# Two token groups at once through a mixture of experts, and a contiguous read in a Fourier layer

## What was changed

Each expert stage m now handles one pair of experts for two groups of 512 tokens. Group 0 lies on partitions 0 to 63 and group 1 on partitions 64 to 127 of N1T, so the two first-layer matmuls use different row halves of TensorE. For group 1 the two experts of a pair are swapped, so the four 64 x 64 blocks of the second layer, without the zero blocks that were multiplied before, use four different quadrants. GpSimd sums the gated results of experts 0 to 3 into N1, VectorE those of 4 and 5, and the final layer norm runs over 512 columns at a time instead of 256. In the loop, forward columns read R in the order in which it lies, and the transposes of U read PSUM at a stride instead; ScalarE makes both copies into Zt, and VectorE takes a quarter of the copy into V.

```diff
--- before.py
+++ after.py
@@ -271,9 +271,9 @@
         VT, PR, PT, Y1 = [Hf[:, NT * i:NT * i + NT] for i in range(4)]
         N1, N1T, T0, T1 = [Ff[:, NT * i:NT * i + NT] for i in range(4)]
         RHS = QT
-        H1 = [KT[:, 512 * i:512 * i + 512] for i in range(3)]
-        H2 = [VT[:, 512 * i:512 * i + 512] for i in range(3)]
-        GP = PR[:, 0:1536]
+        H1 = [[KT[:, 1024 * k + 512 * i:1024 * k + 512 * i + 512] for i in range(2)] for k in range(2)]
+        H2 = [[VT[:, 1024 * k + 512 * i:1024 * k + 512 * i + 512] for i in range(2)] for k in range(2)]
+        GP = Hf[:, NT:NT + 3072]
         OUT = T0
         fo = sb("fo", 2, 2, 32)
         wb = sb("wb", 5, 128)
@@ -348,18 +349,21 @@
             sp.wait_ge(T["zero"], 1)
             for e in range(E):
                 r, q = slice(64 * (e % 2), 64 * (e % 2) + 64), 128 * (e // 2) + 64 * (e % 2)
-                sp.dma_start(ew2[r, q:q + 64], ew[r, 384 + 64 * (e // 2):448 + 64 * (e // 2)]).then_inc(T["t_load"], 16)
                 sp.dma_start(ew3[r, q:q + 64], ew[r, 576 + 64 * (e // 2):640 + 64 * (e // 2)]).then_inc(T["t_load"], 16)
+            for a in range(2):
+                for b in range(2):
+                    sp.dma_start(ew2[64 * a:64 * a + 64].rearrange("q (p b m) -> q b p m", b=2, m=64)[:, b],
+                                 ew[64 * b:64 * b + 64, 384:576].rearrange("q (p m) -> q p m", m=64)).then_inc(T["t_load"], 16)
             sp.wait_ge(pe_g, L * BP)
             sp.dma_start(ew1, ew[:, 0:384]).then_inc(T["t_load"], 16)
             od = out.rearrange("(h p i) x d -> p i x h d", p=2, i=2)
             ov = OUT.rearrange("p (h i d) -> p i h d", i=2, d=D)
-            for n in range(8):
-                i, j = n // 4, n % 4
-                sp.wait_ge(T["y_sb"], n + 1)
-                for p in range(2):
-                    sp.dma_start(od[p, i][:, 4 * j:4 * j + 4], ov[64 * p:64 * p + 64, i, 4 * j:4 * j + 4]).then_inc(stored, 16)
+            for j in range(4):
+                sp.wait_ge(T["y_sb"], j + 1)
+                for i in range(2):
+                    for p in range(2):
+                        sp.dma_start(od[p, i][:, 4 * j:4 * j + 4], ov[64 * p:64 * p + 64, i, 4 * j:4 * j + 4]).then_inc(stored, 16)
             sp.wait_ge(stored, 16 * 16)
@@ -444,8 +448,7 @@
                 if last:
                     pe.wait_ge(zt_last, 2 * (n - (L - 1) * BP) + 2)
                 else:
-                    pe.wait_ge(zt_act, n + 1)
-                    pe.wait_ge(zt_dve, n + 1)
+                    pe.wait_ge(zt_act, 2 * n + 2)
                 own_wait()
                 for j in range(8):
                     for b in range(2):
@@ -482,8 +485,8 @@
                         g = 2 * i + h
                         for j in range(2):
                             r = slice(64 * j, 64 * j + 64)
-                            a = mm(ps[32 * g:32 * g + 32, 6 + j, :].rearrange("p (w g x) -> p w g x", w=16, x=2), K("col_fwd")[r, :],
-                                   R[r, i, 16 * h:16 * h + 16].rearrange("p g w x -> p w g x"), start=True, stop=True)
+                            a = mm(ps[32 * g:32 * g + 32, 6 + j, :], K("col_fwd")[r, :],
+                                   R[r, i, 16 * h:16 * h + 16].rearrange("p g w x -> p (g w x)"), start=True, stop=True)
                 a.then_inc(pe_c, 1)
             def rows_fwd(n, final=False):
+            pe.wait_ge(T["t_load"], 16 * 11)
+            def experts_1(m):
+                j, p = m // 3, m % 3
+                if m:
+                    pe.wait_ge(T["l1_sb"], 2 * m)
+                for i in range(2):
+                    r = slice(64 * i, 64 * i + 64)
+                    mm(ps[:, i, :], ew1[r, 128 * p:128 * p + 128], N1T[r, 512 * j:512 * j + 512], start=True, stop=True).then_inc(T["l1_ps"], 1)
+            def experts_2(m):
+                p = m % 3
+                pe.wait_ge(T["l1_sb"], 2 * m + 2)
+                if m:
+                    pe.wait_ge(T["l2_sb"], 2 * m)
+                for i in range(2):
+                    for k in range(2):
+                        e = (k + i) % 2
+                        r = slice(64 * k, 64 * k + 64)
+                        a = mm(ps[64 * e:64 * e + 64, 2 + i, :], ew2[r, 128 * p + 64 * e:128 * p + 64 * e + 64], H1[m % 2][i][r, :], start=True, stop=True)
+                    a.then_inc(T["l2_ps"], 1)
+            def experts_3(m):
+                p = m % 3
+                for i in range(2):
+                    pe.wait_ge(T["l2_sb"], 2 * m + i + 1)
                     if m >= 2:
-                        pe.wait_ge(T["l1_sb"], m - 1)
-                    mm(ps[:, m % 2, :], ew1[r, 128 * p:128 * p + 128], N1T[r, 512 * j:512 * j + 512], start=True, stop=True).then_inc(T["l1_ps"], 1)
-            def experts_2(n):
-                for p in range(3):
-                    m = 3 * n + p
-                    pe.wait_ge(T["l1_sb"], m + 1)
-                    if m >= 2:
-                        pe.wait_ge(T["l2_sb"], m - 1)
-                    mm(ps[:, 2 + m % 2, :], ew2[:, 128 * p:128 * p + 128], H1[p], start=True, stop=True).then_inc(T["l2_ps"], 1)
-            def experts_3(n):
-                for p in range(3):
-                    pe.wait_ge(T["l2_sb"], 3 * n + p + 1)
-                    if n:
-                        pe.wait_ge(T["l3_rd"], 3 * n - 2 + p)
+                        pe.wait_ge(T["l3_rd"], 2 * m - 3 + i)
                     else:
-                        pe.wait_ge(T["nb_sb"], p + 1)
+                        pe.wait_ge(T["nb_sb"], 2 * m + i + 1)
                     for k in range(4):
-                        a = mm(ps[:, 4 + p, 128 * k:128 * k + 128], H2[p][:, 128 * k:128 * k + 128], ew3[:, 128 * p:128 * p + 128],
+                        a = mm(ps[:, 4 + (2 * m + i) % 4, 128 * k:128 * k + 128], H2[m % 2][i][:, 128 * k:128 * k + 128], ew3[:, 128 * p:128 * p + 128],
                                start=True, stop=True)
                     a.then_inc(T["l3_ps"], 1)
             experts_1(0)
+            experts_1(1)
             experts_2(0)
-            experts_1(1)
+            experts_1(2)
+            experts_2(1)
             pe.wait_ge(T["gate"], 1)
             for k in range(2):
-                experts_1(n)
-                experts_2(n)
-                experts_3(n)
+            for m in range(2, 12):
+                if m < 11:
+                    experts_1(m + 1)
+                experts_3(m - 1)
+                experts_2(m)
+            experts_3(11)
@@ -776,13 +785,20 @@
             def zt_a(n):
                 act.wait_ge(pe_f, n + 1)
-                dst, src = zt_part(1)
-                cp(dst, src).then_inc(zt_act, 1)
+                for kyp in range(2):
+                    dst, src = zt_part(kyp)
+                    cp(dst, src).then_inc(zt_act, 1)
             def v_copy(n, bank=4):
                 act.wait_ge(pe_a, n + 1)
                 for b in range(2):
                     cp(V[:, b, :], ps[:, bank + b, :]).then_inc(v_ready, 1)
+            def v_copy_3(n, turn):
+                act.wait_ge(pe_a, n + 1)
+                cp(V[:, 0, :], ps[:, 4, :]).then_inc(v_ready, 1)
+                act.wait_ge(v_dve, turn + 1)
+                cp(V[:, 1, 256:512], ps[:, 5, 256:512]).then_inc(v_ready, 1)
             def relu(n):
...
@@ -820,18 +836,19 @@
             with act.Fori(0, L - 1) as l:
                 z_copy(l)
+                act.wait_ge(b1_ready, l + 1)
                 zt_a(l * BP)
                 v_copy(l * BP, 6)
                 zt_a(l * BP + 1)
                 relu(l * BP)
+                v_copy(l * BP + 1)
                 with act.Fori(0, BP - 2) as t:
                     n = l * BP + t
-                    v_copy(n + 1)
                     relu(n + 1)
                     zt_a(n + 2)
                     x1_copy(n)
+                    v_copy_3(n + 2, l * (BP - 2) + t)
                 n = l * BP + (BP - 1)
-                v_copy(n)
                 relu(n)
                 x1_copy(n - 1)
@@ -899,35 +916,41 @@
                 act.wait_ge(T["rh_ps"], j + 1)
                 act.activation(RHS[0:64, 512 * j:512 * j + 512], ps[0:64, 4 + j, :], ACT.Relu, bias=W("rb1")[0:64, :]).then_inc(T["rh_sb"], 1)
-            def hidden_1(n):
-                    act.wait_ge(T["l2_ps"], 3 * n + p + 1)
-                    act.activation(H2[p], ps[:, 2 + (3 * n + p) % 2, :], ACT.Relu, bias=W("eb2")[:, p:p + 1]).then_inc(T["l2_sb"], 1)
+            def hidden_1(m):
+                for i in range(2):
+                    act.wait_ge(T["l1_ps"], 2 * m + i + 1)
+                    act.activation(H1[m % 2][i], ps[:, i, :], ACT.Relu, bias=W(("eb1", "eb1s")[i])[:, m % 3:m % 3 + 1]).then_inc(T["l1_sb"], 1)
+            def hidden_2(m):
+                for i in range(2):
+                    act.wait_ge(T["l2_ps"], 2 * m + i + 1)
...
+                act.activation(so2[:, 2, 8 * j:8 * j + 8], so2[:, 1, 8 * j:8 * j + 8], ACT.Sqrt).then_inc(T["lo_std"], 1)
             act.wait_ge(T["lg_sh"], 1)
```

(151 more changed lines are left out.)

## What the kernel has to compute

```python
for i in range(4):   # h is (64, 32, 64, 64)
    x1 = fourier_layer(h, fw[i])          # rfft2, mix 2 x 12 x 12 modes, irfft2
    x1 = relu(conv1x1(x1, w1_w[i], w1_b[i]))
    h = h + conv1x1(x1, w2_w[i], w2_b[i])
h = conv1x1(relu(conv1x1(h, q1_w, q1_b)), q2_w, q2_b)   # 64 images x 64 tokens x 64
h = layernorm(h + attention(h))
# mixture: E = 6 experts, D = H = 64, the two best of six
rh = relu(h @ router_w1 + router_b1)
top_w, top_i = top_k(softmax(rh @ router_w2 + router_b2), 2)
h1 = relu(einsum('bsd,edh->bseh', h, expert_w1) + expert_b1)
h2 = relu(einsum('bseh,ehf->bsef', h1, expert_w2) + expert_b2)
eo = einsum('bsef,efo->bseo', h2, expert_w3) + expert_b3
out = layernorm(h + sum(take(eo, top_i) * softmax(top_w)))
```

## The kernel as it stood

| | before |
|---|---|
| median time | 1173.29 us (1171.71 to 1173.33) |
| the profiled execution's own time, its span | 1175.07 us, 1173.2 us |
| PE, DVE, ACT, POOL busy | 90%, 76%, 51%, 17% of the span |
| one turn of the loop over pairs, at 486.11 us | 7.24 us |
| stretch with the router and the first experts, 1077 to 1097 us | PE busy 19.3 of 20 us, granted clock 0.66 |
| experts, 1097 to 1161 us | PE busy 63.6, DVE 58.7, ACT 28.9 of 64 us, granted clock 1.00 |
| mean DVE operation on 128 x 512 in the last stages | 0.69 us |

### Profiler output for the unedited kernel

How to read it: one execution, slowest core, us unless ns; L and a number is a source line. 1 busy time by engine, 2 the same in 40 slices (tenths; PEclk the granted TensorE clock), 3 DMA queues, 4 the chain that set the end, 5 groups by cost and what they waited for, 6 DMA issues and landing times.

```text
span 1173.2 us, 87609 instructions
## 1 busy us (share of the span) xinstructions
PE 1054.4 (90%) x40142; PEld 648.5 (55%) x40142; DVE 889.8 (76%) x1354; ACT 594.3 (51%) x1135; POOL 202.9 (17%) x276
## 2 busy tenths in 40 slices
PE   4769999999779999999769999999879999996995
PEld 2545555555445555555455555555465666554453
DVE  3748888888637888888828888888837777585797
ACT  1545555555335555555335555555337887614352
POOL 0000045423100011111000011111013333230000
PEclk9899999999879999999989999999979999997898
DMA  6005600030000300000000400000000000000000
GB/s 242 2 4 68 76 0 0 0 161 0 3 4 1 161 0 0 0 0 0 2 5 2 161 0 0 0 0 0 1 5 8 0 0 0 8 1 1 1 14 23
DMA packets 41736, 27.95 MB, mean 24 GB/s; under 512 B 39752, under 2 KB 40904, under 8 KB 41160
## 3 DMA queue, kind: packets, MB, share of 16 engines
q1 hardware_dynamic: 41672, 26.97, 7.9%
HBM read 25.92 MB, written 1.05 MB: 23 GB/s over the span
## 4 chain that ended last, share of the span: by engine, by line
PE 83%; DVE 5%; issue 4%; ACT 2%; POOL 0%; DVEq 0%; ACTq 0%; POOLq 0%
PE ps L474 12%; PE ps L439 12%; PE ps L455 12%; PE ps L515 11%; PE ps L485 10%; PE ps L502 9%; PE ps L529 4%; PE ps L548 4%; PE ps L711 2%; PE ps L719 2%; PE ps L729 2%; ACT R L791 1%; PE ps L620 1%; DVE RT L1011 1%; PE ps L649 1%
## 5 line engine op out<-in xcount | busy, mean ns | idle before, releaser
L791 ACT ACTIVATE R<-ps 128x512 f32<-128x512 f32 x384 | 203.7, 625 | 183.3 <-PE ps L474 183.3
L1011 DVE STREAM_TRANSPOSE RT<-R 128x1024 f32<-128x1024 f32 x192 | 237.7, 1239 | 28.8 <-ACT R L791 21.7
L1301 POOL COPY Zs<-Z 128x288 f32 (+1 forms) x128 | 91.9, 718 | 688.3 <-PE ps L439 630.6
L1022 DVE STREAM_TRANSPOSE UT<-ps 128x512 f32<-128x512 f32 x192 | 186.7, 1047 | 0.0
L439 PEld LDWEIGHTS ps<-w1c,Zs 64*32 64x32 f32 x12288 | 132.1, 106 | 97.4 <-issue 96.8
L455 PE MATMUL ps<-cs,Zt 64*64 64x64 f32 x8192 | 154.7, 224 | 10.9 <-issue 7.5
L455 PEld LDWEIGHTS ps<-cs,Zt 64*64 64x64 f32 x8192 | 137.0, 137 | 46.9 <-issue 42.0
L439 PE MATMUL ps<-w1c,Zs 64*32 64x64 f32 x12288 | 153.9, 228 | 9.6 <-POOL Zs L1301 7.3
L474 PE MATMUL ps<-V,cs 25*64 25x512 f32 x2048 | 146.2, 619 | 3.1 <-issue 0.9
L785 ACT COPY V<-ps 128x512 f32<-128x512 f32 x192 | 105.3, 602 | 77.4 <-PE ps L455 77.4
L515 PE MATMUL ps<-RT,qs 128*32 128x256 f32 x2048 | 137.6, 383 | 7.4 <-DVE RT L1011 3.1
(11 more groups left out here) (181 smaller groups left out, 1045.8 us busy)
## 6 DMA issues: line engine op xcount, KB each, us to landing
fws<-in_fw SPq DMA_DIRECT2D x4, 4608.0 KB, 13.9
fws<-in_x SPq DMA_DIRECT2D x64, 64.0 KB
out<-fws SPq DMA_DIRECT2D x16, 64.0 KB, 2.1
cs<-in_const SPq DMA_DIRECT2D x1, 825.5 KB, 7.2
sm<-in_small SPq DMA_DIRECT2D x1, 435.0 KB, 5.0
fws<-in_ew SPq DMA_DIRECT2D x12, 16.0 KB, 2.4
R<-in_ew SPq DMA_DIRECT2D x1, 192.0 KB, 2.3
pbd<-in_pT SPq DMA_DIRECT2D x4, 0.4 KB
```

The lines of the kernel that those rows point to most:

```text
L791: act.activation(r_part(g), ps[:, g, :].rearrange("p (w a x) -> p w a x", w=4, x=2), ACT.Relu).then_inc(r_ready, 1)
L1011: ve.transpose(RT[:, i].rearrange("p a b c d -> p (a b c d)"), R[:, i].rearrange("p a b c -> p (a b c)")).then_inc(rt_ready, 1)
L1022: ve.transpose(UT[:, :, 16 * j:16 * j + 16].rearrange("p m c -> p c m"), ps[:, 6 + j, :].rearrange("p (c x) -> p c x", x=32)).then_inc(ut_ ...
L1301: po.tensor_copy(Zs[:, :, :, 0:NKX], Z[:, :, :, bass.ds(t, 1), :].rearrange("p k x a i -> p k (a i) x")).then_inc(zs_ready, 1)
```

## Forecast, written ahead of the run

TensorE was taken to bound both the loop of the first three layers and the experts. Savings of 20 us in the experts (22 less 2 lost ahead of the gate) and 2 us in the loop gave 1151 us, range 1141 to 1161 us.

## Timing with the edit

The kernel now needs 1.2% less time.

The kernel takes 1158.01 us (1154.75 to 1160.69, four runs) against 1172.5 us before (1170.98 to 1173.33, four runs): a ratio of 0.9877, interval 0.9848 to 0.9906, or 14.5 us less. The profiled execution took 1157.25 us with a span of 1155.4 us, 17.8 us less than the profiled one of before.

What follows compares the result with a forecast made beforehand.

Steps and rivals of the forecast that it cites:

- The size of a pair: First two expert layers: two calls on different tiles take 1.1 us, where one call alone takes about 1.0 us.
- The rest of the experts: Experts: about 11 us saved in each of two layers, 22 us; about 2 lost ahead of the gate, so 20 us.
- the third layer's, forecast to stay: Experts, third layer: its calls, 2.68 us for twelve, stay as they were.
- VectorE stayed below TensorE's pace: Experts: TensorE takes about 4.0 us a stage; VectorE, thirteen operations of about 0.7 us in three stages, stays below.
- nearly all of the faster read turns into a wait: Loop: forward columns near 1.12 us from 1.25, inverse columns wait for H's addition; 0.02 us a turn, 2 us over 90.
- Slower transposes of U: Loop: transposes of U each 0.3 us longer from strided reads, 31 us over 90 turns, kernel 1184 us; slower 0.05.

## Review

### Why the prediction was right, and where it was off

**The main cause.** The kernel became 14.5 us faster because two groups of tokens share TensorE in the first two expert layers. With both groups sent through the same part of the array, and all else as in the changed kernel, a stage took 5.75 us instead of 4.06 us and the kernel 18 us more; with the change of the experts alone it took 18.3 us less than before by the ratio (14.7 us by the medians). VectorE's relief gains nothing without the overlap, but its work had to shrink with it: 58.4 us before, against the 48.8 us that the stretch takes now. That this was needed follows from these two numbers; no kernel had the overlap without it.

**The size of a pair.** The prediction put a pair of calls on different tiles at 1.1 us against 2.0 us one after the other. Measured: 1.06 us in the first layer, 1.02 us in the second, against 1.91 and 1.86 us with the overlap taken away. The Trainium skill, "TensorEngine Tiling (Array Packing)", section "Theoretical Speedup", gives up to twice the speed where one dimension is 64 or less. The traces agree, at 1.8 times in both layers.

**The rest of the experts.** The prediction took 22 us off TensorE's work and wrote off 2 of them ahead of the gate (the router's weights for the experts), where other engines are waited for. TensorE's busy time in the stretches from the router on fell by 22.2 us: the first two layers' matmuls took 53.2 us before and 30.2 us after, and the third layer's, forecast to stay, went from 22.7 to 24.5 us. Ahead of the gate it fell by 5.6 us and the stretch by 3.5, so 2.1 us went lost as said. The stretch behind the gate shrank by 15.1 us and the end by 0.6, 19.2 us in all against 20 forecast. Two terms were missed. The third layer's eight calls take 1.98 us in their new place between the others, where the twelve in a row before would have given 1.79 us (2.68 x 8 / 12). And the last two stages have no first layer to cover the ReLU, which costs 1.5 us. VectorE stayed below TensorE's pace as said, 35.5 busy of 48.8 us.

**The loop: nearly all of the faster read turns into a wait.** This held. In a turn, the forward columns fell from 1.25 to 1.09 us, but the inverse columns, the next stage, kept beginning 1.25 us after them, because they wait for VectorE's addition into H. With the signal of that addition given half an addition earlier, they began after 1.01 us. The prediction gave 0.02 us a turn, 2 us in all; the median turn fell by 0.06 us. In sum the three layers were 3.1 us shorter in the profiled executions, but kernels with the same loop differ there by 2.6 us in one pair and 4.6 us in another, and the read alone made the kernel 1.3 us faster with an interval that includes none. What the prediction missed is that most turns of before (53 of 89) took 7.30 us and not the 7.24 us that it had read from one of them: in those the two additions took 0.93 us. With the contiguous read they stay below 0.90 us in every turn, 0.87 us in the median. So the small gain came through a shorter addition, a path that the prediction did not have.

**Slower transposes of U.** This strongest counter-case did not happen: 1048 ns each before, 1046 ns after.

**The time itself.** The forecast was 1151 us, 7 us below the measured 1158.01 us, inside the range of 1141 to 1161 us. The gain was forecast at 22 us and measured at 14.5. The two stretches that the prediction priced gave what it said: the experts 19.2 us and the loops 3.1 us. What it put at nothing, without a reason, is the rest of the kernel, which took 4.5 us longer in the profiled execution, ahead of the first mixing matmul (2.0 us) and in the last layer (2.1 us) above all. The remaining 3.3 us are scatter: the profiled execution of before was 2.6 us above its median (1175.07 against 1172.5 us), that of after 0.8 us below.

A part of the 4.5 us comes with the change of the experts. TensorE's very first matmul waits for the load of a table of small constants, which the change makes three columns wider. It began at 10.2 to 10.5 us in the three kernels without this change and at 11.7 to 12.0 us in the five with it. The table's own load, before and after (KB, us from issue to landing):

```profile
sm<-in_small SPq DMA_DIRECT2D x1, 435.0 KB, 5.0
...
sm<-in_small SPq DMA_DIRECT2D x1, 436.5 KB, 5.8
```

Its issue also comes 0.7 us later (5.20 and 5.86 us), behind that of a table that did not change. These about 1.5 us go with the change in all eight traces; whether the three columns are the cause was not tried. From its first mixing matmul to the output head the last layer took 161.2 to 163.5 us in the three kernels and 163.6 to 165.0 us in the five: a cost of the change or scatter, which stays open. Whether the new split of the Zt and V copies costs anything stays open. The kernel with the change of the experts alone stood at 0.9844 (0.982 to 0.9868) of the time before and the whole change at 0.9877 (0.9848 to 0.9906); the intervals overlap, and the split was not run by itself.

### What to carry to other kernels

Where an engine is busy without gaps and a matmul uses 64 of 128 rows, or multiplies blocks of zeros, packing two of them side by side can be worth nearly the whole of one (here 1.06 us for a pair that took 1.91 us), if the engine that takes up the results keeps the new pace. Look at the start of the kernel too: here it became about 1.5 us later with a change at its end. A stage made faster between two others helps only if nothing else has to be done by the time the next one starts. Measure from start to start, since ends of matmuls are modelled and a full row of them can hide a wait. An experiment on a wait must move its signal and leave the work as it is; splitting a stage whose tiles run side by side only moves the wait into it.

### What the runs showed of the hardware

An instruction of forward columns (64 x 32 tile, 512 columns) that reads R in pairs of float32, 128 bytes apart, took 688 ns on average, and 610 ns in order, and eight such calls need 1.21 and 1.01 us from their start to that of the next stage, where it waits for nothing else. The Trainium skill, "SBUF — State Buffer", section "Door 1: The DMA port swizzle", says in a note that at least two hits to a 16-byte line are needed for full bandwidth, and that each crossing to a new line costs something. Taken as a count of hits, the pairs, with two to a line, would be free; the measurement differs, and it decides.

VectorE's addition into H, 144 elements at a stride, took 499 to 505 ns on average over the three layers in the three kernels whose forward columns read R at a stride, and 480 to 484 ns in the five that read it in order, whatever else they changed. Forward columns run while the addition does. That their read of SBUF is what disturbs it is argued from this pattern; it was not isolated.
